# A decoder layer for 32 sequences: one straight program per engine in place of a loop over groups, shared PSUM banks, keys spread by DMA

### Which function is being tuned?

```python
# 1: gated linear recurrence, 1024 channels, over the 64 steps of a sequence
a_proj, i_proj, v = jnp.split(x @ W_aiv, 3, axis=-1)
a = sigmoid(a_proj + decay_bias); i = sigmoid(i_proj)
h = scan(a, sqrt(max(1 - a * a, 1e-8)) * (i * v))     # with the reference's clamps
x = layernorm(x + h @ W_mix + b_mix)
# 2: attention to ctx, 16 heads of 8, padding masks
score = where(mask, q @ k.T / sqrt(8), -1e9)
x = layernorm(x + ((softmax(score) * mask @ v) @ Wp.T + bp) * mask)
# 3: a shared expert and 8 routed ones of 64 hidden units, top 2 by sqrt(softplus(logits))
x = layernorm(x + silu(x @ sW1 + sb1) @ sW2 + sb2 + sum_e combine_e * expert_e(x))
```

### Which lines change?

The loop over groups is gone. Each engine gets one straight list of blocks for all four groups (TensorE's has blocks of up to three groups side by side). A table gives each result its PSUM bank, and each TensorE block waits for the last reader of its bank (`after`). The scaling and masking of keys to one head per row, a GpSimd product, becomes 16 DMAs for two tiles from a scaled copy into a cleared tile (eight times, 128 in all). Layer norms: the root is a power on GpSimd, and `x * rstd - mean * rstd` is applied by ScalarE, where before ScalarE took the root, VectorE the reciprocal, and VectorE (norms 1 and 2) or GpSimd (norm 3) applied it. The attention's mask is folded into the product with the reciprocal. b_mix is added with the copy of the mixed states. `q_buf` and `iv_buf` become rings of six, `r1` is doubled. Every table load of ScalarE is written out, 61 in all.

```diff
-        ZA, ZI, ZV, SC, TR, PV, CB, MX = bank
+        held = lambda what, n: bank[int(BANKS[what][n])]
+        BANKS = {
+            "za": "10076406426573406332146022227627",
+            "zi": "42256127722632352177026240600306",
+            "scores": "71061645467541655441634537160476",
...
+            def spread_keys(c):
+                sp.wait_ge(prep_copied, prep_at(f"c{c * KT // TG}"))
+                if c >= 2:
+                    sp.wait_ge(score_ready, KT * (c - 1))
+                for half in range(2):
+                    for h in range(HH):
+                        rows = slice(half * S + h * DK, half * S + (h + 1) * DK)
+                        sp.dma_start(kexp[c % 2][rows, :, h, :],
+                                     cT[rows, c * KT:(c + 1) * KT, :]).then_inc(kexp_made[c % 2], 16)
...
-            def keys(g, t):
-                nc.gpsimd.tensor_tensor(kexp[t % 2][:, :, :],
-                                        cT[:, bass.ds(g * TG + t, 1), :].to_broadcast([P, HH, P]),
-                                        kmask[:, :, None].to_broadcast([P, HH, P]), ALU.mult).then_inc(kexp_made, 1)
+            def inverse_root(n, g):
+                nc.gpsimd.tensor_tensor(rstd[n][:, :], ve[n][:, :], minus_half[:, :], ALU.pow).then_inc(root_made[n], 1)
+                nc.gpsimd.tensor_tensor(drop[n][:, :], less[n][:, :], rstd[n][:, :], ALU.mult).then_inc(rstd_made[n], 1)
...
-            def project(g, ct):
-                for p, (z, ready) in enumerate(((ZA, za_ready), (ZI, zi_ready), (ZV, zv_ready))):
-                    if not (first(g) and ct == 0):
-                        pe.wait_ge((a_made, i_made, iv_made)[p], g * CT + ct)
-                    nc.tensor.matmul(z[:, :], waiv_sb[:, p, ct * P:(ct + 1) * P], xT[:, bass.ds(g * TOK, TOK)],
-                                     start=True, stop=True).then_inc(ready, 1)
+            def project(g, ct, part, what, ready, after):
+                emptied(after)
+                nc.tensor.matmul(held(what, g * CT + ct)[:, :], waiv_sb[:, part, ct * P:(ct + 1) * P],
+                                 xT[:, g * TOK:(g + 1) * TOK], start=True, stop=True).then_inc(ready, 1)
...
+            project_a(1, 7, after=(mixT_made, 1))
+            turn_x1(0, after=(iv_made, 10))
+            project_v(1, 5, after=(a_made, 15))
+            scores(0, 0, after=(a_made, 13), second=(x1T_made, 1))
+            project_a(2, 0, after=(iv_made, 11))
+            project_a(2, 1, after=(i_made, 15))
...
+            def normalise(n, g, r):
+                act.wait_ge(rstd_made[n], g + 1)
+                for t in range(TG):
+                    nc.scalar.activation(r[:, t, :], r[:, t, :], ACT.Identity, bias=drop[n][:, t:t + 1],
+                                         scale=rstd[n][:, t:t + 1]).then_inc(xn_made[n], 1)
...
+            table("sqrt_and_others")
+            gate_sqrt(1, 6)
+            gate_sqrt(1, 7)
+            gate_square(2, 1)
+            table("natural_log_exp_and_others")
+            exps(0, 3)
...
-                nc.vector.tensor_scalar(rdenm[:, t % 2, :], rden[:, t % 2, :], mask_q[:, t:t + 1], None,
-                                        ALU.mult).then_inc(rdenm_made, 1)
-                nc.vector.tensor_tensor(attn[:, t, :].rearrange("p (h c) -> p h c", c=DK), pv[:, :, 0:DK],
-                                        rdenm[:, t % 2, :].unsqueeze(2).to_broadcast([P, NH, DK]),
-                                        ALU.mult).then_inc(attn_made, 1)
+                nc.vector.scalar_tensor_tensor(attn[:, t, :].rearrange("p (h c) -> p h c", c=DK), pv[:, :, 0:DK],
+                                               vec[:, R_MASK + T:R_MASK + T + 1],
+                                               rden[:, t, :].unsqueeze(2).to_broadcast([P, NH, DK]),
+                                               ALU.mult, ALU.mult).then_inc(attn_made, 1)
```

More of the change, by code:

```diff
@@ L216, in decoder_layer @@
         tile = lambda ap, t: ap[:, t * P:(t + 1) * P]
[L218 to L242, removed]
+        parts = MT + 2
         block = stack.enter_context(nc.Block())
@@ L306, in _ @@
                                     pattern=[[-1, P]], channel_multiplier=1).then_inc(ident_made, 1)
[L307 to L313, removed]
+            step(nc.gpsimd.memset(minus_half[:, :], -0.5))
             step(nc.gpsimd.memset(sel[:, :, :], 0.0))
@@ L402, in drain, with spaces @@
-            def drain(gB, gC):
-                for t in (2, 3):
-                    keys(gB, t)
-                    values2(gB, t)
-                norm3(gC)
-            groups(iteration, drain, norm3, pool)
+                    pool.wait_ge(v2_made, 2 * g + half + 1)
+            def spaces():
+                for n in range(2):
+                    nc.gpsimd.memset(kexp[n][:, :, :, :], 0.0).then_inc(kexp_cleared, 1)
+                for n in range(2):
+                    step(nc.gpsimd.memset(v2[n][:, :, :, :], 0.0))
+                    step(nc.gpsimd.memset(v2[n][0:S, :, :, DK:VC], 1.0))
+                    last = nc.gpsimd.memset(v2[n][S:P, :, :, VC + DK:2 * VC], 1.0)
+                    if n == 0:
+                        step(last)
+                last.then_inc(v2_cleared, 1)
+                pool.wait_ge(v2_cleared, 1)
@@ new lines, in _ @@
+            clamp(0, 0)
+            clamp(0, 1)
+            clamp(0, 2)
+            clamp(0, 3)
+            spaces()
+            clamp(0, 4)
+            clamp(0, 5)
+            clamp(0, 6)
+            clamp(0, 7)
+            clamp(1, 0)
+            clamp(1, 1)
+            clamp(1, 2)
+            clamp(1, 3)
+            values2(0, behind=(a_clamped, 12))
+            inverse_root(1, 0)
+            clamp(1, 4)
+            clamp(1, 5)
+            clamp(1, 6)
+            clamp(1, 7)
@@ L474, in scores, with turn_probs, values @@
+            def turn_probs(g, u, after=None):
+                U = g * UNITS + u
+                pe.wait_ge(exp_made, U + 1)
+                emptied(after)
+                for p in range(PAIRS):
+                    last = nc.tensor.transpose(tile(held("probs", U), p), tile(prob[u % PB], p), ident[:, :])
+                last.then_inc(prob_turned, 1)
+            def values(g, u, after=None):
                 t, half = divmod(u, 2)
+                U, T = g * UNITS + u, g * TG + t
+                pe.wait_ge(prob_copied, U + 1)
@@ L497, in scores @@
[L497 to L513 removed]
+                    pe.wait_ge(v2_made, 2 * (g + 1))
@@ L811, in _ @@
-            head_start(pe, score_ready, pT_ready, pv_ready, attnT_ready, x1T_ready)
-            pe.wait_ge(ident_made, 1)
-            for n in range(EARLY):
-                prep(n)
-            pe.wait_ge(prep_copied, EARLY)
-            groups(iteration, drain, finish, pe)
+                last.then_inc(part_done, 1)
+            prep(0)
+            project_i(0, 0)
+            prep(1)
+            project_a(0, 0)
+            project_a(0, 1, after=(prep_copied, 1))
+            project_v(0, 0)
@@ new lines, in _ @@
+            table = nc.scalar.preload_act_table_set
+            prep_copy(0)
+            table("sigmoid_and_others")
+            gate_i(0, 0)
+            prep_copy(1)
+            gate_a(0, 0)
+            gate_a(0, 1)
+            gate_i(0, 1)
+            gate_square(0, 0)
+            gate_a(0, 2)
+            gate_square(0, 1)
+            gate_a(0, 3)
+            gate_square(0, 2)
+            gate_a(0, 4)
+            gate_i(0, 2)
+            prep_copy(2)
+            prep_copy(3)
+            table("sqrt_and_others")
@@ new lines, in _ @@
+            gate_sqrt(0, 0)
+            gate_sqrt(0, 1)
+            gate_square(0, 3)
+            gate_sqrt(0, 2)
+            gate_sqrt(0, 3)
+            table("sigmoid_and_others")
+            gate_i(0, 3)
+            prep_copy(4)
+            gate_i(0, 4)
+            gate_a(0, 5)
+            prep_copy(5)
+            gate_i(0, 5)
+            gate_a(0, 6)
+            gate_square(0, 4)
+            gate_i(0, 6)
+            prep_copy(6)
+            gate_a(0, 7)
+            table("sqrt_and_others")
@@ new lines, in _ @@
+            gate_sqrt(0, 4)
+            table("sigmoid_and_others")
+            gate_i(0, 7)
+            gate_a(1, 0)
+            gate_square(0, 5)
+            gate_square(0, 6)
+            gate_i(1, 0)
+            gate_a(1, 1)
+            table("sqrt_and_others")
+            gate_sqrt(0, 5)
+            gate_sqrt(0, 6)
+            table("sigmoid_and_others")
+            gate_a(1, 2)
+            gate_square(0, 7)
+            gate_square(1, 0)
+            prep_copy(7)
+            gate_i(1, 1)
@@ new lines, in _ @@
+            table("sqrt_and_others")
+            gate_sqrt(0, 7)
+            gate_square(1, 1)
+            prep_copy(8)
+            gate_sqrt(1, 0)
+            gate_sqrt(1, 1)
+            table("sigmoid_and_others")
+            gate_i(1, 2)
+            gate_square(1, 2)
+            prep_copy(9)
+            gate_a(1, 3)
+            gate_i(1, 3)
+            gate_i(1, 4)
```

(317 more changed lines are left out.)

1781 lines of the change are left out of this document (945 added, 836 removed).

### Where does the old version spend its time?

How to read it: one execution, slowest core, us unless ns; L and a number is a source line. 1 busy time by engine, 2 the same in 40 slices (tenths; PEclk the granted TensorE clock), 3 DMA queues, 4 the chain that set the end, 5 groups by cost and what they waited for, 6 DMA issues and landing times.

```text
span 405.1 us, 4960 instructions
## 1 busy us (share of the span) xinstructions
PE 318.4 (79%) x1474; PEld 160.6 (40%) x1474; DVE 282.5 (70%) x618; ACT 204.5 (50%) x315; POOL 103.2 (25%) x133
## 2 busy tenths in 40 slices
PE   2988539698884898988869989958699786988681
PEld 1432303323333544233348543324286323646341
DVE  2299995394979956889887659795979464454641
ACT  2595802545764236585672265874740483523360
POOL 7112970121272001304420311244300332000303
PEclk9996956898795599996975999996958995569596
DMA  7992000000000000000000000000000000000100
GB/s 219 247 188 45 3 0 0 0 0 0 2 0 1 2 0 0 2 2 0 2 0 2 0 26 0 0 0 0 0 0 0 26 0 0 3 2 0 28 1 26
DMA packets 15456, 8.36 MB, mean 21 GB/s; under 512 B 1733, under 2 KB 15436, under 8 KB 15436
## 3 DMA queue, kind: packets, MB, share of 16 engines
q1 hardware_dynamic: 15378, 8.11, 8.7%
q10 hardware_dynamic: 58, 0.01, 0.0%
HBM read 7.07 MB, written 1.05 MB: 20 GB/s over the span
## 4 chain that ended last, share of the span: by engine, by line
PE 50%; DVE 24%; issue 12%; ACT 10%; POOL 2%; DMA 1%; DVEq 0%; ACTq 0%; POOLq 0%
PE bank L448 18%; PE bank L462 6%; PE bank L494 6%; DVE h_buf L1139 5%; PE bank L615 5%; PE bank L504 4%; DVE q_buf L1147 3%; PE bank L517 3%; DVE q_buf L1151 3%; DVE smax L1162 2%; PE bank L489 2%; ACT L843 2%; ACT q_buf L859 2%; DVE prob L1165 2%; PE bank L526 1%
## 5 line engine op out<-in xcount | busy, mean ns | idle before, releaser
L448 PE MATMUL bank<-xT,waiv_sb 128*128 128x512 f32 (+1 forms) x192 | 105.9, 696 | 10.1 <-ACT a_buf L843 5.6
L448 PEld LDWEIGHTS bank<-xT,waiv_sb 128*128 128x128 f32 x192 | 39.5, 218 | 66.6 <-issue 45.8
L341 POOL TENSOR_SCALAR a_buf<-a_buf 128x512 f32<-128x512 f32 x32 | 23.1, 722 | 163.3 <-ACT a_buf L843 163.3
L1132 DVE TENSOR_TENSOR iv_buf<-bank,iv_buf 128x512 f32<-128x512 f32 x32 | 21.8, 680 | 34.0 <-PE bank L448 21.9
L1154 DVE TENSOR_TENSOR_SCAN h_buf<-a_buf,q_buf 128x520 f32<-128x520 f32 x32 | 44.3, 1383 | 1.1
L843 ACT ACTIVATE a_buf<-bank,vec 128x512 f32<-128x512 f32 x32 | 22.0, 687 | 44.0 <-PE bank L448 43.9
L462 PE MATMUL bank<-h_buf,wmix_sb 128*128 128x512 f32 x64 | 35.4, 682 | 11.2 <-DVE h_buf L1154 11.2
L1139 DVE TENSOR_TENSOR_SCAN h_buf<-a_buf,restart 128x520 f32<-128x520 f32 x32 | 43.1, 1360 | 0.0
L349 POOL TENSOR_SCALAR r<-r,mv,rstd 128x128 f32<-128x128 f32 x16 | 12.7, 806 | 108.8 <-DVE rstd L1204 108.8
L494 PE MATMUL bank<-kexp,x1T 64*64 64x512 f32 x128 | 38.3, 678 | 0.0
L357 POOL TENSOR_TENSOR kexp<-cT,kmask 128x1024 f32<-128x1024 f32 x16 | 32.0, 1997 | 19.4 <-PE bank L494 18.4
(11 more groups left out here) (160 smaller groups left out, 460.4 us busy)
## 6 DMA issues: line engine op xcount, KB each, us to landing
ctx_key<-in_ctx_dram SPq DMA_DIRECT2D x2, 1024.0 KB, 14.0
waiv_sb<-in_L_attn_W_aiv_dram SPq DMA_DIRECT2D x4, 384.0 KB, 6.1
x_nat<-in_x_dram SPq DMA_DIRECT2D x4, 256.0 KB, 7.3
ctx_nat<-in_ctx_dram SPq DMA_DIRECT2D x4, 256.0 KB, 3.4
out_dram<-r SPq DMA_DIRECT2D x4, 256.0 KB, 2.3
wmix_sb<-in_L_attn_W_mix_dram SPq DMA_DIRECT2D x1, 512.0 KB, 6.9
w_sb<-in_L_ffn_rW_dram SPq DMA_DIRECT2D x2, 256.0 KB
wp_nat<-in_L_xattn_Wp_dram SPq DMA_DIRECT2D x1, 64.0 KB
```

The costliest lines, as they stand in the source:

```text
L448: nc.tensor.matmul(z[:, :], waiv_sb[:, p, ct * P:(ct + 1) * P], xT[:, bass.ds(g * TOK, TOK)], start=True, stop=True).then_inc(ready, 1)
```

### How long did it take before?

| | before |
|---|---|
| median of three runs | 408.69 us (407.94 to 412.6) |
| profiled execution | 406.84 us, span 405.1 us |
| granted TensorE clock, mean | 0.824 |
| busy: TensorE / VectorE / ScalarE / GpSimd | 318.4 / 282.5 / 204.5 / 103.2 us |
| HBM read / written | 7.07 / 1.05 MB |

### What was expected?

The prediction took the fixed order, one bank per result kind and groups starting with their iteration, as the bound; VectorE's 266 us of work plus 16, 36 and 40 us idle made 358, some 361 timed; forecast 362 us, range 340 to 386.

### Faster or slower?

The edit saved 25.1% of the run time.

The median went from 408.31 us to 306.42 us (four runs each; ratio 0.7493, 95% interval 0.7425 to 0.7561). The profiled execution took 306.72 us, its span is 304.9 us, and the mean granted clock of TensorE rose from 0.824 to 0.967. In the comparisons further down some executions of the kernel before were slow as a whole (413.7 to 415.1 us), and the ratios leave those out.

The account below looks back on a forecast made before the run.

Parts of the forecast that it names:

- the mechanism: Whole span: no engine full, fixed order binds; results take any free bank, next group's projections and gates fill holes.
- The idle time that VectorE would keep: VectorE over the whole span: 92 us left idle, 16 at the start, 40 between, 36 at the end.
- TensorE's work: TensorE over the whole span: its work stays as it is, 318 us.
- the head: VectorE in the first 45 us: 16 us idle, as before the change.
- the middle: VectorE between 45 and 330 us: idle time falls from 66 us to about 40.
- the drain: VectorE, 330 to 405 us: idle falls from 40 to about 36 us; last group's attention, routing and experts stay serial.
- VectorE's own work: VectorE, whole span: from 282.5 us busy to some 266, losing the mask product and two normalisations.
- The forecast's second sum: TensorE, whole span: 318 us of work plus 12, 18 and 15 idle make 363 us.
- The work moved off VectorE and GpSimd: VectorE loses mask product (7.3 us) and two normalisations (4.7 us, second about the same); GpSimd's key products become 128 DMAs.
- The rival, a ScalarE stopped by table loads: ScalarE: 15 extra table loads (19 us) ahead of awaited exponentials and gates, holes giving nothing: near 425 us; slower 0.08.

### Why was the prediction wrong?

The direction was right, and so was the mechanism as far as it went: the engines were not full, and free banks with an order across groups fill their holes. 362 us was forecast, 340 to 386 as the range, and 306.42 us came: the gain was 102 us and not 46. Two steps failed. The idle time that VectorE would keep was put too high, and TensorE's work was taken for fixed, though a good part of its busy time was a lower clock and another part score products that did not run side by side.

**The main cause, and that it is one thing of two parts.** With the moved work and the paired scores kept, but the order of before and one bank per projection kind, the kernel took 391.97 us; with the new order and free banks it takes 306.42. So 85.6 of the 102 us are the order with its banks. Neither does it alone: free banks in the old order gave some 9 us (382.87), the new order with one bank per projection kind gave nothing as it stands (394.63) and 39.5 us with a TensorE list fitted to those banks (352.46). Part of this rests on one or two executions (382.87, 394.63, 352.46): the 9 us are uncertain by some microseconds, the other differences are tens of them. The variants with the old order keep score halves together, use a common pool of five banks where before had one per kind, and write out 30 table loads, so they are not the kernel before itself; the 16 us between 391.97 and the 408.31 of before hold these and the moved work together. With the old order and one bank per kind ScalarE also waits 59.9 us for the GpSimd product behind the root (15.5 in the kernel after), so part of the 85.6 us may be the moved norms in an order that was not made for them. How much an order fitted on all four engines would get out of fixed banks was not tried.

**The idle time that stays (the largest miss).** The forecast added VectorE's work and its idle time, and left 92 us idle: 16 at the head, 40 in the middle, 36 in the drain. Measured, 52.1 us stayed: 10.7 in the first 30 us (and no more up to 45), 17.0 from 30 to 260 us, 24.4 after. The middle was a guess that two fifths of 66 us would be filled, with no working behind it; the waits show why most of it was. VectorE's waits ahead of the first product with a projection, 33.8 us before, fell to 1.8, and those ahead of the score maximum from 19.9 to 1.9. The second and 21.9 us of the first are waits for a result that TensorE could have made earlier, had its order and its bank allowed; the other 11.9 us are waits for ScalarE. Those for a reply within one group remain and have not fallen: 7.0 us for the router's logits (3.2 before) and 5.2 us for the experts' sum (3.6 before). The drain shrank as well, since most of the last group's attention now runs ahead of it: its score maxima stand between 245.6 and 262.5 us, where before they ran from 327.5 to 362.9, inside the drain. The third group's experts still fall into it.

**VectorE's own work.** 266 us were forecast and 252.8 measured. The normalisations and the mask product were counted; not counted was that the two scans and the two products behind them, 136.9 us before, would take 127.8. With norms 1 and 2, the mask product and the key product put back they take 139.8 us. In that run's trace 13 of these instructions overlap a key product of GpSimd, and they account for 12.8 us more than as many that have no GpSimd instruction beside them: so the lengthening goes with the key product.

**TensorE's work was taken as 318 us and fixed.** The forecast's second sum, 318 us of TensorE's work with 45 us of idle time, came to 363 us and seemed to confirm the first; by it no time under 318 was possible. But 318.4 us was busy time at a mean clock of 0.824, of which 143 us of the span stood at the half level. Without the score products it went from 280.1 to 237.5 us, a ratio of 0.848, and the clock's ratio is 0.824 to 0.967, or 0.852: the lower clock accounts for these 42.6 us. The full level stayed where TensorE's holes had closed (1.00 and 87% busy from 30 to 140 us, where 0.76 and 70% stood between 45 and 135); that the closing raised it was not shown apart from the rest of the change. A busy engine does not mean a full clock: from 345 to 360 us before, TensorE was busy 14.4 of 15 us at the half level. With the order of before, free banks and otherwise the kernel after, the same instructions took 300.7 us at 0.821.

**The paired scores were missed altogether.** The forecast said that the change leaves TensorE's work as it is. But the change issues the score products of both row halves side by side, where before the halves came one after the other, each behind its own bias product. At the full clock a half took 1.08 us before, and both together take 1.09 us now. With a bias product put back between the halves their busy time goes from 18.3 to 34.4 us and the kernel to 319.86, so 13.4 us hang on it. The Trainium skill, "TensorEngine Tiling (Array Packing)", section "Tiling Modes", says that there are four tiles of 64 rows and 64 columns, and that different tiles can work in parallel. The trace agrees, with 38.3 us for two at a time before and 18.3 us for four.

**The work moved off VectorE and GpSimd** was in the sum as some 16 us of VectorE. With norms 1 and 2, the mask product and the key product put back into the kernel after, it took 333.78 us, 27.4 more, about as much as the 26.6 us by which VectorE's busy time grows. VectorE is 97% busy from 30 to 140 us, and there its work counts; but TensorE's busy time grew by 17.7 us in the same run at a clock of 0.908, and how the 27.4 us divide was not shown. With the old order the moved work and everything else that is left make 16 us. So 85.6, 13.4 and 27.4 us overlap and don't add up to 102.

**The rival, a ScalarE stopped by table loads, did not come.** The forecast's way to a slower kernel was 15 extra loads in front of what the others wait for, 425 us. The trace has 62 loads of 1283 ns, 79.5 us, against 46 before, and ScalarE went from 50% to 77% busy. That is no stop, but it isn't free either: ScalarE is now the largest part of the chain that ended last, 32% against 10% before, and 34 us of that chain are table loads, against 16 before. What fewer loads would give in the new order was not run. None of the waits that the profile lists for TensorE, VectorE, ScalarE or GpSimd in the kernel after is for a key DMA.

### What carries over to other kernels?

Where several engines are each 50 to 80% busy and a fixed bank per kind of result ties the order, price the order and the banks as one change: here the banks alone gave a tenth of what both gave, and the order alone nothing, or under a half once TensorE's list was fitted to the fixed banks. Before busy time of TensorE is used as a floor, convert it to the full clock (here 318.4 us at 0.824 is some 262 us): what a throttled stretch shows is not all work. When the holes are closed, small amounts of work count nearly in full on more than one engine (here 13.4 of 16.1 us on TensorE, and 27.4 us of time beside 26.6 us more work on VectorE), so the small savings should be taken together with the order.

### What did the runs show of the hardware?

- Score products of 64 rows and 64 columns in the four quarters of the array cost half the busy time when all four stand side by side in TensorE's list: 18.3 us against 34.4 us for 128 instructions, with a mean of 644 and 615 ns for one. One product that uses all rows between the halves is enough to lose it. At the full clock four such instructions in two quarters took 1.08 us and eight in all four took 1.09 us.
- VectorE operations with both inputs in SBUF ran longer in the kernel whose keys are a GpSimd product: the first scan 1380 against 1262 ns, the product after the root 864 against 736 ns, while the gate product, which reads a PSUM bank, took 674 against 678 ns. In the trace with the key product the first scan took 1.21 to 1.24 us with no GpSimd instruction beside it, and in the four cases beside a key product 1.22, 1.25, 2.93 and 2.94 us. The Trainium skill, "SBUF — State Buffer", section "Who interferes with whom", says that a VectorE instruction with two SBUF inputs contends with a GpSimd instruction that reads SBUF. These times agree.
- The power on GpSimd took 1300 ns for 128 x 4 elements, and ScalarE's normalisations waited 15.5 us for the product behind it in four places. It is the largest wait of ScalarE that is left.
- The granted clock of TensorE stood at one of two levels, full (2.4 GHz) and half (1.2 GHz): 143 of 405 us at half before, 20 of 305 after. Taken at their mean clocks, the busy times of TensorE without the score products agree: 280.1 us at 0.824 and 237.5 us at 0.967 are 231 and 230 us at full.
